# Second attention: ScalarE writes the mask of one more bank of scores, and TensorE adds the scores to it

## The edit

A new tile ZC holds 128 columns of zeros (written by GpSimd) and behind them the 128 columns of the causal mask (copied by ScalarE). In every group ScalarE writes this pattern twice into the second bank of scores, 512 columns in all (`mask_next`), once VectorE has read the old scores there; this comes in ScalarE's order right ahead of the exponential of the group two before. TensorE then accumulates the scores onto it with one matmul and leaves out the matmul that added the mask. TensorE now waits for this write, where it waited for VectorE's reading of the bank. The very first group and the third bank stay as they were.

```diff
+        ZC = sb("ZC", [P, 256], BF16)
...
+            g.memset(ZC[:, 0:128], 0.0).then_inc(half_mask, 1)
             g.memset(PRS[:, :].bitcast(F32), 0.0).then_inc(m_zero, 1)
...
+            def mask_next(n):
+                act.wait_ge(s_max, 3 * n - 1)
+                s.activation(PS[:, 512:1024].rearrange("p (j k) -> p j k", k=256),
+                             ZC[:, :].unsqueeze(1).broadcast_to([P, 2, 256]), ACT.Copy).then_inc(next_mask, 1)
...
                     if begins(b) and gr == 0:
                         mask_first(2)
+                    if not last or gr < 2:
+                        mask_next(b * GROUPS + gr + 2)
                     exps(b, gr)
                     if not last or gr < 1:
                         mask_first(b * GROUPS + gr + 3)
...
             act.wait_ge(ld_cb, 16)
+            act.wait_ge(half_mask, 1)
+            s.activation(ZC[:, 128:256], causal, ACT.Copy).then_inc(half_mask, 1)
+            act.wait_ge(half_mask, 2)
             mask_first(1)
+            mask_next(1)
             sequence(0, 0, True, False)
...
                 dst = PS[:, 512 + j * 256:1024 + j * 256]
+                if j == 0 and (not begins(b) or gr > 0):
+                    pe.wait_ge(next_mask, n)
+                    mm(dst, QS[gr][:, 128:256], KM[gr][:, 0:512], start=False, stop=True, skip_group_check=True
+                       ).then_inc(s_mm, 1)
+                    return
                 mm(dst, QS[gr][:, 128:256], KM[gr][:, j * 256:(j + 2) * 256], start=True, stop=True,
                    skip_group_check=True)
                 mm(dst.rearrange("p (j k) -> p j k", k=256)[:, :, 128:256], ident_bf,
```

More of the change, by code:

```diff
@@ L208, in two_layers @@
             sem(n) for n in ("st_mm", "prob", "masked", "pv_mm", "u_cp", "u_tr", "u_rec", "o_norm"))
-        first_mask = sem("first_mask")
+        first_mask, half_mask, next_mask = (sem(n) for n in ("first_mask", "half_mask", "next_mask"))
         o_tr, o_cp, o_mm, x3_done = (sem(n) for n in ("o_tr", "o_cp", "o_mm", "x3_done"))
```

## What the kernel has to compute

```python
q = split_heads(x @ Wq) + pos[None, None]
k = split_heads(x @ Wk) + pos[None, None]
v = split_heads(x @ Wv)
scores = jnp.einsum('bhqd,bhkd->bhqk', q, k) * DIM_K ** (-0.5)
causal_mask = jnp.triu(jnp.ones((S, S), dtype=bool), k=1)
scores = jnp.where(causal_mask[None, None], m_inf, scores)
attn = jax.nn.softmax(scores, axis=-1)
out = jnp.einsum('bhqk,bhkd->bhqd', attn, v)
```

## Baseline

| what | value |
|---|---|
| time, median of 3 runs (lowest, highest) | 929.11 us (928.53, 929.8) |
| the profiled execution's own time | 929.8 us |
| its span | 927.9 us |
| PE busy over the span | 885.8 us, 95% |
| DVE busy over the span | 746.9 us, 80% |
| ACT busy over the span | 554.5 us, 60% |
| attention, 300 to 340 us: PE, DVE, ACT busy | 39.79, 35.95, 30.08 of 40 us |
| attention, 220 to 260 us: PE, DVE, ACT busy | 40.00, 32.60, 29.04 of 40 us |
| granted TensorE clock in both stretches | 1.00 |

### One profiled run, no edit

One profiled execution on the slowest core, in us unless ns is written; L12 is line 12 of the kernel. 1 busy time (PEld: TensorE's weight loads), 2 busy tenths in 40 slices (PEclk: granted clock), 3 DMA queues, 4 the chain that ended last, 5 costly groups with the idle time before them and its releaser, 6 DMA issues.

```text
span 927.9 us, 19248 instructions
## 1 busy us (share of the span) xinstructions
PE 885.8 (95%) x5228; PEld 697.6 (75%) x5228; DVE 746.9 (80%) x1625; ACT 554.5 (60%) x909; POOL 572.1 (62%) x672
## 2 busy tenths in 40 slices
PE   3888799999999999999999999999999999999998
PEld 2666577777777777787887887887887887888886
DVE  5886867888888977898798798798798798796664
ACT  0344366777776777655656656656655656655554
POOL 6121675565566678676667567567567567566665
PEclk9999789999999999999999999999999999999999
DMA  9200224333333333344334434334334334344431
GB/s 346 90 0 1 35 38 59 52 55 50 54 49 56 52 56 100 111 129 125 122 122 132 122 123 132 119 124 135 116 123 135 119 123 132 123 130 125 135 126 57
DMA packets 65567, 93.57 MB, mean 101 GB/s; under 512 B 11088, under 2 KB 30672, under 8 KB 65264
## 3 DMA queue, kind: packets, MB, share of 16 engines
q1 hardware_dynamic: 65432, 92.89, 36.6%
q10 hardware_dynamic: 88, 0.10, 0.1%
HBM read 77.15 MB, written 3.15 MB: 87 GB/s over the span
## 4 chain that ended last, share of the span: by engine, by line
PE 87%; DVE 5%; ACT 3%; POOL 2%; issue 1%; DMA 1%; SPq 0%; ACTq 0%; POOLq 0%; DVEq 0%
PE PS L855 7%; PE PS L856 7%; PE PS L857 6%; PE PT L855 6%; PE PT L857 6%; PE PT L856 6%; PE PB L1272 6%; PE PB L1274 6%; PE PB L1271 6%; PE PS L1018 4%; PE PB L1054 3%; PE PT L1041 3%; PE PT L1043 3%; PE PS L1001 2%; PE PS L1020 2%; PE PB L1058 1%
## 5 line engine op out<-in xcount | busy, mean ns | idle before, releaser
L1794 DVE TENSOR_TENSOR BUF<-PS,CWB 128x512 f32<-128x512 f32 x256 | 175.4, 685 | 82.7 <-ACT PS L789 80.6
L789 ACT ACTIVATE PS<-PS 128x512 f32<-128x512 f32 x256 | 149.1, 582 | 144.0 <-PE PS L857 143.1
L1476 DVE TENSOR_REDUCE PRS<-PS 128x2 fp32r<-128x512 f32 (+1 forms) x192 | 128.8, 686 | 23.6 <-PE PS L1001 15.2
L1802 DVE TENSOR_TENSOR BUF<-BUF,PT 128x512 f32<-128x512 f32 x192 | 131.9, 687 | 9.8
L563 POOL TENSOR_TENSOR PRX<-BUF,PRX 128x512 fp32r<-128x512 f32 x64 | 83.8, 1309 | 51.9 <-ACT PRX L799 51.6
L563 POOL TENSOR_TENSOR WL<-BUF,WH 128x512 fp32r<-128x512 f32 x64 | 82.8, 1294 | 52.8 <-ACT WH L799 52.6
L563 POOL TENSOR_TENSOR PRY<-BUF,PRY 128x512 fp32r<-128x512 f32 x64 | 83.4, 1302 | 49.6 <-ACT PRY L799 49.6
L681 ACT ACTIVATE BUF<-PT 128x1536 f32<-128x1536 f32 x64 | 92.9, 1451 | 28.3 <-PE PT L1043 28.3
L855 PE MATMUL PS<-YHI,GUH 128*128 (+1 forms) x264 | 104.8, 397 | 0.0
L856 PE MATMUL PS<-YLO,GUH 128*128 (+1 forms) x264 | 103.7, 393 | 0.0
L857 PE MATMUL PS<-YHI,GUL 128*128 (+1 forms) x264 | 103.3, 391 | 0.0
(11 more groups left out here) (373 smaller groups left out, 2199.7 us busy)
## 6 DMA issues: line engine op xcount, KB each, us to landing
CWB<-CWD SPq DMA_DIRECT2D x512, 128.0 KB, 2.8
YLO<-YHI SPq DMA_DIRECT2D x96, 48.0 KB
YLO<-HL SPq DMA_DIRECT2D x94, 48.0 KB
GUW<-gu SPq DMA_DIRECT2D x1, 4224.0 KB, 16.4
WD<-wd SPq DMA_DIRECT2D x1, 2112.0 KB, 21.4
X<-x SPq DMA_DIRECT2D x4, 512.0 KB, 5.9
out<-X SPq DMA_DIRECT2D x8, 256.0 KB, 2.8
YHI<-HL SPq DMA_DIRECT2D x32, 48.0 KB
```

Of the source, the lines that this page charges most:

```text
L789: s.activation(EG[u % 3], EG[u % 3], ACT.Silu).then_inc(e_silu, 1)
L1476: v.tensor_reduce(M2[gr % 2][:, at:at + 32 * (512 // k):32], PS[:, bank * 512:(bank + 1) * 512].rearrange("p (j k) -> p j k", k=k), AX.X, ...
L1794: v.tensor_tensor(SIL[u % 2], EG[u % 3], CW[u % SLOTS], ALU.mult).then_inc(e_act, 1)
L1802: v.tensor_tensor(PRF[u % 4], SIL[u % 2], EU[u % 3], ALU.mult).then_inc(e_prod, 1)
```

## Forecast, written ahead of the run

TensorE was taken to bound the attention, busy 39.79 of 40 us. Ten sequences at +3.4 us in all, six at -1.1 us in all and 1 us for exponentials gave about +3 us: 932.0 us, between 923.5 and 940.

## Timing with the edit

New time over old: 1.0074, so slower.

The changed kernel takes 935.72 us, the median of 4 runs (935.13 to 936.63), against 929.38 us before. The ratio is 1.0074, 95% interval 1.0062 to 1.0087: 0.74% slower, 6.3 us. The profiled execution took 936.63 us and has a span of 934.6 us.

A forecast was written before the change was run, and what follows sets the result against it.

The forecast's parts named there:

- slower as the likeliest: Whole kernel: slower by over 0.2% had chance 0.53, within 0.2% 0.17, faster by over 0.2% 0.3.
- ten sequences at 0.82: Attention sequences with VectorE's routing work, its readings late: each loses 0.82 us and gains 0.48, together +3.4 us.
- 0.48 a sequence: Attention, TensorE: the gain from spared mask matmuls in a sequence of four groups, 0.12 us apiece.
- The spared matmuls, up to 63 x 0.12 = 7.5 us: Attention, TensorE: 63 groups lose a 256-column matmul of 0.12 us, sparing up to 7.5 us if nothing new makes it wait.
- The write behind the two copies in the turn of the second group, 0.65 us late: Attention: ScalarE, held by query and key copies until 303.10, ends its write at 303.70, making TensorE 0.65 us late.
- The next turn 0.17 us late, nothing in the two others: Attention: next group's write ends at 307.11, its matmul started at 306.94, so 0.17 us late; two other groups no delay.
- Six sequences without routing work, only 0.3 us late, and so a gain: Attention: in six sequences VectorE's readings come earlier, delay 0.3 us against 0.48 spared, together -1.1 us.
- The later exponentials, 1 us: Attention, ScalarE: the exponential stands behind the new write, expected to cost another 1 us.
- The strongest way to the other side, 923 us: Attention: engines slide, ScalarE's write fits the slack, delays shrink, most of 7.5 us is kept; faster had chance 0.3.

## Review

### Why the prediction was right, and which of its terms were mis-sized

The main cause: the changed kernel is 0.74% slower (935.72 us against 929.38), because TensorE, which bounds the attention, has to wait for a new link. The second bank of scores was free for it as soon as VectorE had read the old scores; now ScalarE must first write 512 columns, 0.60 us, behind that reading. With ScalarE's write kept, but into memory that nobody waits for, and the mask matmul gone, the kernel took 925.33 us (ratio 0.9961), so the dependency alone costs 1.13%, 10.5 us. The spared matmuls give back 3.5 to 3.8 us of it. In the 52 turns of the third to the fifteenth sequence the changed kernel took 203.7 us, the one with the write aside 194.3, and the one before 198.3.

Point by point:

- **Direction and size.** 932.0 us was predicted, between 923.5 and 940, with slower as the likeliest; 935.72 was measured. The predicted loss was 3 us, the measured 6.3 us. The forecast was a sum of some 10 us of delays (ten sequences at 0.82, six at 0.3), 7.7 us spared (0.48 a sequence) and 1 us for later exponentials. The delays came out at 10.5 us, so the loss was forecast at half its size because the spared matmuls were put at twice their worth. That the delays agree so well in sum is partly luck, as single ones were off both ways.
- **The spared matmuls, up to 63 x 0.12 = 7.5 us: mis-sized, half of it.** The price of one was right: the first turn of each sequence, where nothing waits, became 0.12 us shorter. But with the matmul left out and nothing in its place the whole kernel gained only 3.8 us (924.64 against 928.44, ratio 0.9962). The next thing on TensorE needs VectorE's last reading of the group, and TensorE came there too early: that wait grew from 0.2 to 3.5 us between 130 and 350 us, about what is missing (2.2 us in the kernel with the write aside as well). The prediction read TensorE's 39.79 of 40 busy us as if all of a spared matmul were time won; some of the matmuls stood where TensorE would otherwise have waited.
- **The write behind the two copies in the turn of the second group, 0.65 us late: right, a little too large, and the bulk of the loss.** The trace shows the copies end at 306.31 us, the write at 306.89, and TensorE idle for 0.63 us. Over 13 sequences the matmul onto the second bank started 0.52 us later behind that onto the first (0.80 instead of 0.28), and this turn grew from 3.86 to 4.33 us. (The forecast took half of two overlapping readings for the end of the first, 0.05 us too early, and no hand-over from ScalarE to TensorE, 0.14 us; neither decides here, where the copies hold ScalarE.) With the bank of this one group masked by TensorE as before the kernel took 927.64 us: 7.2 us come back from a quarter of the writes.
- **The next turn 0.17 us late, nothing in the two others: partly wrong.** The second bank started 0.12 us later in the third turn and 0.11 us in the fourth, where none was expected; only the first kept its distance. Over the ten sequences with routing work the four distances together grew by 0.82 us, the predicted number, but as 0.54, 0.15 and 0.12 us in the second, third and fourth turn instead of 0.65, 0.17 and nothing: the sum is luck in part.
- **Six sequences without routing work, only 0.3 us late, and so a gain: missed, in both of its terms.** Over the second to fifth sequence, without routing work, the four turns together took 15.67 us instead of 15.40, a loss of 0.27, where a gain of 0.18 was expected (over the ten with it they lost 0.45, and 0.34 was expected). Against the two kernels without the mask matmul and without the dependency (15.33 and 15.16 us) the delay was 0.34 to 0.51 us instead of 0.3, and those kernels' own gain over the one before 0.07 to 0.24 us instead of 0.48. The second turn grew there by 0.40 us as well. The two copies on ScalarE stand in every sequence, and so does the delay behind them; it doesn't hang on VectorE's routing work.
- **The later exponentials, 1 us: not shown.** With the same write made aside at the same place the kernel took 929.1 us against 928.44, ratio 1.0004 (0.9994 to 1.0015): 0.4 us by the ratio, with room up to 1.4 us, and 0.5 us more in the 52 turns. The exponential comes later, but in the trace of the kernel before it ended at 304.43 us and the next matmuls onto its source started at 305.54, so about 1 us was free.
- **The strongest way to the other side, 923 us, if the delays shrink into the slack:** they didn't. In the kernel before 0.54 us lay between the end of VectorE's reading and the matmul onto the bank; even where the write stood first in ScalarE's order, it and its two hand-overs took 0.77 us.

Why the delay is as long as it is has two parts, each shown. The place: with the write moved ahead of the copies, at the same length, that turn fell from 4.33 to 3.93 us and the 52 steady turns from 203.7 to 198.6 us. The kernel took 932.59 us, as a part of the gain is hidden: this order makes TensorE wait 1.39 us in the first turn, and four of its nine runs had a mean granted clock of 0.984 where the changed kernel's had 0.986 to 0.990 (at 0.990 it took 929.65 to 930.96 us, the changed kernel 935.13). The length: with a write of 64 columns at the old place, 0.21 us long, the kernel took 928.01 us. At the best place the full write is still too long: it started when the reading had ended, and the second bank's matmul came 0.62 us behind the first's, not 0.28. The two parts overlap: with the write moved, with it shortened, or with the one behind the copies left out, the kernel gains 3.9, 8.1 and 7.2 us, so they can't be added.

Open is a small rest. The four turns of a sequence lose 0.76 us of distance and gain 4 x 0.12 us by the matmuls, which would make 0.28 us more; with the 0.25 us that the matmuls were worth when left out alone it would be 0.51 us. Measured were 0.42 us, in between; how the two combine in one kernel wasn't tried apart. Of the spans' difference of 6.7 us about 1.6 lie in the first experts, where the granted clock was at its lower level for some 3 us in the profile after and not in that before. With the mask matmul left out alone, or the write made aside alone, the profile shows such a stretch too, with both at once it doesn't; so it is not laid to the change, and whether the change makes it likelier stays open.

### What to carry to other kernels

Before moving work from the busiest engine to a freer one, ask not how busy the freer one is but whether its result is needed in the gap between the last reader of a buffer and its next writer: here ScalarE had the room (0.6 us per group cost nothing clear of the noise, and at most 1.4 us in all, when nobody waited for it), and the same 0.6 us cost 10.5 us as a link between VectorE and TensorE. Look in the timeline for when the reader ends, what the freer engine has in its queue just then, and when the bounding engine needs the buffer, for each step of the cycle apart, as one step in four carried most of the loss. And take a spared instruction on a busy engine at its full price only where the next one waits for nobody.

### What the runs showed of the hardware

ScalarE's write into PSUM took 0.60 us for 512 columns and 0.22 us for 64 (medians of 63), so (0.60 - 0.22) / 448 = 0.85 ns per column and a fixed part of 0.17 us. The Trainium skill, "ScalarE: Activation LUTs", section "What ACT_TABLE_LOAD costs", puts an activation with immediate scale and bias at 186 ns and 0.833 ns per element; the trace agrees within 0.02 us.

A matmul that waited for ScalarE's write started 0.14 to 0.15 us after the write's recorded end (306.89 and 307.04 us with the full write, 300.02 and 300.16 with the short one), and ScalarE's write some 0.03 us after VectorE's reading, where ScalarE was free and a reading is taken as 0.69 us long (310.39 and 310.41 us in the changed kernel, 303.28 and 303.30 with the write ahead of the copies). So the added link costs a hand-over besides its 0.60 us.

The granted clock rose from 0.50 (1.2 GHz) to 1.00 at different times in the first attention turns: before 116 us with the mask matmul left out alone, after 122 us in the kernel before and in the changed one. The first eight turns took 32.8, 35.4 and 35.0 us. Whether the edits or chance set the time isn't shown.
